# The last stage of a vision-transformer tower with a new order of work on every engine

**Trace summary.** How to read it: one execution, slowest core, us unless ns; L and a number is a source line. 1 busy time by engine, 2 the same in 40 slices (tenths; PEclk the granted TensorE clock), 3 DMA queues, 4 the chain that set the end, 5 groups by cost and what they waited for, 6 DMA issues and landing times. The chain is left out here.

```text
span 641.2 us, 25147 instructions
## 1 busy us (share of the span) xinstructions
PE 560.6 (87%) x10842; PEld 501.3 (78%) x10842; DVE 474.3 (74%) x1413; ACT 414.1 (65%) x760; POOL 31.1 (5%) x54
## 2 busy tenths in 40 slices
PE   2697768659999999999999897899999999975897
PEld 2465524549999999999999676789999888974786
DVE  2348878778999888888888798667777767653367
ACT  3173686368788888888887722467777774695440
POOL 0000000020100000000000000001011010011000
PEclk9998759669999999999999999799999999988799
DMA  9900410401111111111111300200000002000000
GB/s 211 328 12 2 148 55 2 100 4 50 39 48 47 39 47 47 47 47 47 38 47 49 116 3 1 65 2 4 4 4 3 3 4 76 2 1 1 1 17 22
DMA packets 37151, 28.58 MB, mean 45 GB/s; under 512 B 3728, under 2 KB 34113, under 8 KB 37089
## 3 DMA queue, kind: packets, MB, share of 16 engines
q1 hardware_dynamic: 35734, 26.79, 14.5%
q10 hardware_dynamic: 1354, 0.92, 0.7%
HBM read 16.01 MB, written 1.96 MB: 28 GB/s over the span
## 5 line engine op out<-in xcount | busy, mean ns | idle before, releaser
L1209 PE MATMUL moe_ps<-moe_xm,expert_halves 128*128 128x74 f16 x3072 | 120.1, 200 | 7.1 <-DVE moe_xm L1367 7.0
L1209 PEld LDWEIGHTS moe_ps<-moe_xm,expert_halves 128*128 128x128 f16 x3072 | 113.2, 99 | 8.2 <-DVE moe_xm L1367 6.5
L1296 ACT ACTIVATE moe_gates<-moe_ps,expert_scale 128x1184 f32<-128x1184 f32 x64 | 79.9, 1249 | 17.1 <-PE moe_ps L1223 16.4
L1217 PE MATMUL moe_ps<-moe_state,expert_halves 128*128 128x74 f16 x1984 | 76.9, 196 | 0.0
L1007 ACT COPY moe_ps<-expert_bias 128x1184 f32<-128x1184 f32 x64 | 73.5, 1149 | 2.1
L1217 PEld LDWEIGHTS moe_ps<-moe_state,expert_halves 128*128 128x128 f16 x1984 | 70.8, 97 | 0.0
L1376 DVE SCALAR_TENSOR_TENSOR moe_terms<-moe_gates 128x592 f32<-128x592 f32 x64 | 49.6, 774 | 6.7 <-ACT moe_gates L1296 1.8
L1223 PE MATMUL moe_ps<-moe_state,expert_halves 128*128 128x74 f16 x992 | 43.7, 196 | 0.0
L1385 DVE SCALAR_TENSOR_TENSOR moe_hf<-moe_gates 128x296 f32<-128x296 f32 x64 | 29.9, 468 | 17.7 <-ACT moe_gates L1304 17.7
L1304 ACT ACTIVATE moe_gates<-moe_gates 128x296 f32<-128x296 f32 x64 | 29.2, 457 | 14.2 <-DVE moe_gates L1379 14.2
L1223 PEld LDWEIGHTS moe_ps<-moe_state,expert_halves 128*128 128x128 f16 x992 | 37.5, 97 | 0.0
(11 more groups left out here) (395 smaller groups left out, 1289.4 us busy)
## 6 DMA issues: line engine op xcount, KB each, us to landing
hs<-moe_state SPq DMA_DIRECT2D x32, 148.0 KB, 2.2
moe_later<-moe_state SPq DMA_DIRECT2D x32, 148.0 KB, 2.2
front_region<-in_x_dram SPq DMA_DIRECT2D x6, 576.0 KB, 12.2
gates_f<-in_L_ffn_Wi_dram SPq DMA_DIRECT2D x1, 2048.0 KB, 21.1
gates_f<-in_L_ffn_Wh_dram SPq DMA_DIRECT2D x1, 2048.0 KB, 21.8
rel_pos_scores<-front_second SPq DMA_DIRECT2D x2, 528.0 KB, 3.4
front_second<-rel_pos_scores SPq DMA_DIRECT2D x8, 128.0 KB, 2.7
tail_w<-in_L_ffn_w_dram SPq DMA_DIRECT2D x2, 512.0 KB, 4.4
```

Of the source, the lines that this page charges most:

```text
L1209: last = nc.tensor.matmul(dst, wgt[0][:, ex, q, :], rhs[k], start=False, stop=False, skip_group_check=True)
L1217: nc.tensor.matmul(dst, wgt[1][:, ex, q, :], state[:, 1 - s, 0, ex, :], start=False, stop=False, skip_group_check=True)
L1296: nc.scalar.activation(gates[:, g, :, 0:G, :].rearrange("p e q n -> p e (q n)"), ps[:, g * EG:(g + 1) * EG, 0:G * N], ACT.Tanh, scale=scal ...
```

**Timings so far.**

- median of 3 runs: 640.57 us (639.63 to 642.0)
- the profiled execution: its own time, its span: 642.97 us, 641.2 us
- TensorE busy over the span: 560.6 us (87%)
- VectorE busy: 474.3 us (74%)
- ScalarE busy: 414.1 us (65%)
- GpSimd busy: 31.1 us (5%)
- mean granted TensorE clock: 0.936 of full speed

**Task.**

```python
# end of the thread attention, four threads k
th     = layernorm_k(x + [state_k, attention_k] @ w_beat[k])
h      = h + layernorm(x + concat_k(th) @ w_mix)     # norm gains and shifts folded into w_mix and a row
# mixture of experts on xf = layernorm(h): 8 experts, the best two, and one shared expert
scores = softmax(xf @ gate_w.T)
topk_w, topk_i = top_k(scores, 2);  topk_w = topk_w / (sum(topk_w) + 1e-20)
h1     = relu(einsum('th,ehf->tef', xf, w1) + b1)
eo     = einsum('tef,efh->teh', h1, w2) + b2
out    = h + einsum('te,teh->th', combine, eo) + relu(xf @ sw1 + sb1) @ sw2 + sb2
```

**Modification.** All of it lies in the last stage. (1) Every engine's calls are written in a new order, most of them tile by tile (or one first-layer matmul by one) where they went pair by pair. (2) GpSimd adds the shift row to the layer's inputs beforehand, into the tile `xe`, and the mix takes `xe`; the ten selector matmuls, the tile `first` and two of its fills go. The shift row is now made on all 128 partitions. (3) The experts of tiles 0 to 7 are chosen in one go, and those of tiles 8 and 9 in a second (before: 0 to 5, and 6 to 9); the first subtraction of the second group is put ahead of the first group's shares. (4) The last logits no longer come behind the first four second layers; these begin between first layers of the third and second pair. (5) ScalarE loads its table for the exponential with an idle call ahead of the last inputs' rows.

```diff
-            ROUTES = (range(0, 6), range(6, TILES))
+            ROUTES = (range(0, 8), range(8, TILES))
...
                 def _(pool):
+                    def with_shift(p):
+                        pool.wait_ge(S["shift_sb"], 1)
+                        at = slice(2 * p, 2 * p + 2)
+                        nc.gpsimd.tensor_tensor(xe[:, p * PAIR:(p + 1) * PAIR].rearrange("p (t d) -> p t d", d=D), x1[:, at, :],
+                                                shift_row[:].unsqueeze(1).to_broadcast([P, 2, D]), ALU.add).then_inc(F["shifted"], 1)
+                    for n in range(0, 5):
+                        with_shift(n)
+                    for n in range(0, 5):
+                        finish(n)
...
                 def _(pe):
-                            nc.tensor.matmul(mix_out(t), ident[:], x1[:, t, :], start=True, stop=False)
-                            nc.tensor.matmul(mix_out(t), first[:], shift_row[:], start=False, stop=False)
+                        nc.tensor.matmul(mix_out(t), ident[:], xe[:, t * P:(t + 1) * P], start=True, stop=False)
...
+                    def first_layer(n):
+                        p, e = firsts[n]
+                        if e == E:
+                            pe.wait_ge(F["xt"], p + 1)
+                        if n == 0:
+                            pe.wait_ge(s_thr, TILES)
+                            pe.wait_ge(F["w"], 64)
+                        if n >= 4 and n % 2 == 0:
+                            pe.wait_ge(F["h1_sb"], n - 2)
+                        nc.tensor.matmul(first_out(n), w1[:, e, :], xe[:, p * PAIR:(p + 1) * PAIR], start=True, stop=True).then_inc(F["h1"], 1)
...
+                    for n in range(8, 12):
+                        first_layer(n)
+                    second_layers(0)
+                    second_layers(1)
                     logits(2)
-                    first_layers(1, 6, NE)
                     inputs_turned(3)
-                    first_layers(2, 0, 3)
+                    second_layers(2)
                     logits(3)
-                    first_layers(2, 3, NE)
+                    first_layer(12)
+                    second_layers(3)
+                    for n in range(13, 16):
+                        first_layer(n)
                     inputs_turned(4)
-                    pe.wait_ge(s_mn, TILES)
-                    pe.wait_ge(S["tht_sb"], TILES)
-                    for i in range(4):
-                        second_layers(i)
+                    first_layer(16)
+                    first_layer(17)
                     logits(4)
...
+                    for n in range(18, 24):
+                        first_layer(n)
                     shares_turned(0)
+                    first_layer(24)
+                    first_layer(25)
+                    second_layers(4)
...
                 def _(act):
+                    input_root(4)
+                    exp_table()
+                    input_rows(4)
...
                 def _(v):
-                    best(0)
                     input_measure(4)
                     input_factors(4)
+                    shifted(0)
+                    best(0)
+                    shifted(1)
                     shares(0)
                     outputs(0)
                     best(1)
-                    shares(1)
-                    for p in range(1, PAIRS):
-                        outputs(p)
+                    outputs(1)
+                    base(0)
+                    outputs(2)
+                    outputs(3)
+                    base(1)
+                    shares(1)
+                    outputs(4)
...
+                    outputs(9)
+                    base(4)
```

More of the change, by code:

```diff
@@ L2136, in _, with finish @@
                     nc.gpsimd.memset(comb[:, :, E:NE], 1.0).then_inc(F["ones"], 1)
-                    for p, pair in enumerate(pairs):
-                        at = slice(pair.start, pair.stop)
-                        pool.wait_ge(s_mn, pair.stop)
+                    def with_shift(p):
[3 more added lines that the diff above has]
+                                                shift_row[:].unsqueeze(1).to_broadcast([P, 2, D]), ALU.add).then_inc(F["shifted"], 1)
+                    def finish(p):
+                        at = slice(2 * p, 2 * p + 2)
+                        pool.wait_ge(s_mn, 2 * p + 2)
                         nc.gpsimd.tensor_tensor(mixed[:, at, :], mixed[:, at, :], bn_rows[:, 0, :].unsqueeze(1).to_broadcast([P, 2, D]), ALU.mult).then_inc(F["scaled"], 1)
@@ L2142, in _, with beat @@
                         nc.gpsimd.tensor_tensor(resid[:, at, :], resid[:, at, :], mixed[:, at, :], ALU.add).then_inc(F["fin"], 1)
+                    for n in range(0, 5):
+                        with_shift(n)
+                    for n in range(0, 5):
+                        finish(n)
                 @block.tensor
                 def _(pe):
[L2146 to L2156, removed]
+                    def beat(t):
+                        if t >= 4:
+                            pe.wait_ge(s_thr, t - 3)
+                        at = (4 * t + 1) * B if t < TILES - 1 else 0
+                        cols = slice(at, at + P)
+                        for k in range(K):
+                            dst = ps[0:P, t % 4, k * P:(k + 1) * P]
+                            nc.tensor.matmul(dst, gbt[:, k, cols], wt[:, WB + 2 * k, :], start=True, stop=False)
+                            last = nc.tensor.matmul(dst, aot[:, k, cols], wt[:, WB + 2 * k + 1, :], start=False, stop=True)
+                        last.then_inc(S["beat"], 1)
@@ L2158, in shifts @@
                     def shifts():
                         for k in range(K):
-                            last = nc.tensor.matmul(ps[0:1, 7, 0:P], ncols[:, K + k:K + k + 1], wt[:, WM + k, :], start=(k == 0), stop=(k == K - 1))
+                            last = nc.tensor.matmul(ps[0:P, 7, 0:P], ncols[:, K + k:K + k + 1].to_broadcast([P, P]), wt[:, WM + k, :], start=(k == 0), stop=(k == K - 1))
                         last.then_inc(S["shift_mm"], 1)
[L2163 to L2170, removed]
@@ L2172, in mix, with constants, turned @@
-                    def mix(p):
+                    def constants():
+                        pe.wait_ge(F["const"], 16 * 6)
+                        nc.tensor.transpose(ps[:, 6, 0:E], gw[:], ident[0:E, 0:E])
+                        nc.tensor.transpose(ps[:, 6, 16:16 + NE], b1[:], ident[0:NE, 0:NE]).then_inc(F["wtp"], 1)
+                    def turned(t):
+                        pe.wait_ge(S["thn_a"], K * (t + 1))
+                        if t >= 2:
+                            pe.wait_ge(S["tht_sb"], t - 1)
+                        for k in range(K):
+                            last = nc.tensor.transpose(ps[:, 4 + t % 2, k * P:(k + 1) * P], th[:, K * t + k, :], ident[0:P, 0:P])
+                        last.then_inc(S["tht"], 1)
@@ L2173, in mix @@
+                    def mix(t):
+                        p = t // 2
+                        pe.wait_ge(F["wts"], 2)
+                        pe.wait_ge(F["shifted"], p + 1)
                         if p >= 2:
                             pe.wait_ge(s_mn, pairs[p - 2].stop)
-                        for t in pairs[p]:
-                            nc.tensor.matmul(mix_out(t), ident[:], x1[:, t, :], start=True, stop=False)
-                            nc.tensor.matmul(mix_out(t), first[:], shift_row[:], start=False, stop=False)
-                            pe.wait_ge(S["tht_sb"], t + 1)
-                            for k in range(K):
-                                last = nc.tensor.matmul(mix_out(t), tht[:, k, t * P:(t + 1) * P], wm[:, k, :], start=False, stop=(k == K - 1))
+                        nc.tensor.matmul(mix_out(t), ident[:], xe[:, t * P:(t + 1) * P], start=True, stop=False)
+                        pe.wait_ge(S["wm"], 1)
+                        pe.wait_ge(S["tht_sb"], t + 1)
+                        for k in range(K):
+                            last = nc.tensor.matmul(mix_out(t), tht[:, k, t * P:(t + 1) * P], wm[:, k, :], start=False, stop=(k == K - 1))
@@ L2197, in logits @@
                         last.then_inc(F["lg"], 1)
[L2199 to L2204, removed]
+                    def first_layer(n):
[8 more added lines that the diff above has]
+                        nc.tensor.matmul(first_out(n), w1[:, e, :], xe[:, p * PAIR:(p + 1) * PAIR], start=True, stop=True).then_inc(F["h1"], 1)
                     def second_layers(i):
                         half, t = passes[i]
+                        if i == 0:
+                            pe.wait_ge(s_mn, TILES)
+                            pe.wait_ge(S["tht_sb"], TILES)
                         pe.wait_ge(F["h1_sb"], NE * (t // 2) + 1 + HALF * (half + 1))
@@ L2215, in shares_turned @@
                     def shares_turned(p):
+                        pe.wait_ge(F["ones"], 1)
+                        pe.wait_ge(F["comb"], 1 if 2 * p < ROUTES[0].stop else 2)
                         if p >= 1:
```

(219 more changed lines are left out.)

101 lines of the change are left out of this document (40 added, 61 removed).

**Estimate beforehand.** In the last stage no engine is full; engines waiting for each other in written orders set the end. Waits 12, clock 3 and matmuls 2 make 17 us, less 4 for new waits: about 13 gained, 627 us, range 622 to 634.

**Effect.** Faster: a run takes 3.0% less time than it did.

The median fell from 640.47 us to 621.89 us (618.12 to 623.35, four runs): a ratio of 0.9698, with a 95% interval of 0.9648 to 0.9748. The profiled execution took 623.35 us, its span is 621.5 us, and its mean granted TensorE clock 0.944.

A forecast was written before the change was run, and what follows sets the result against it.

The forecast's parts named there:

- the price of the clock: Last stage, TensorE between 580 and 600 us: slow granted clock after its stops costs about 1.1 and 1.6 us, some 3 us.
- The second step: Last stage, TensorE: new order removes most of 12 us of waits, 8.3 before first layers and 3.7 before turning threads.
- the 4 us: Last stage: new short waits counted against the gain, from four banks and a choice over eight tiles, 4 us.
- The four banks: Last stage: four banks tie TensorE's second layers to VectorE's sums, one of two reasons for 4 us of new waits.
- VectorE's sums: Last stage: sums start about 12 us earlier and no longer pile up at the end, where 4.22 us were piled up.
- a choice over eight tiles: Last stage: it comes later than a choice over six, one of two reasons for 4 us of new short waits.
- The selector matmuls: Last stage: the change takes ten selector matmuls off TensorE, 0.22 us each, 2.2 us, counted as 2 in the sum.
- The way to the other side: Last stage: ScalarE's longer queue stops TensorE, clock stays 0.70 to 0.83 for 30 us or so, 642 us; slower 0.04.

**Why the prediction was too small.**

**The main cause.** The new order keeps TensorE fed, and so at full clock. In the last stage TensorE's waits fell from 13.4 to 2.6 us, the time lost to a slow clock behind them from about 5.5 us to none that the windows show while TensorE works, and 2.2 us of matmuls went; together 18.5 of the 18.7 us by which the stage shortened. That it is the waits and the clock was shown from both sides. In the kernel before, idle matmuls put into the waits, which left TensorE as long without useful work as it had been, kept the clock up and alone shortened the stage by 4.84 us. In the kernel after, the choice of experts put back in front of the last inputs brought one wait of 3.85 us and 3.35 us of slow clock, and the stage grew by 6.64 us.

**The direction was right, and so was the main mechanism; sizes were not.** The forecast said that TensorE's waits for ScalarE and the slow clock behind them cost the stage its time, and that the new order removes most of both. 627 us was forecast, with 622 to 634 as the range; 621.89 us was measured, just below it. The gain was 18.6 us and not 13.

**The step that failed: the price of the clock, the term that missed by most.** It was put at 3 us: busy time of two windows times the clock missing in each. It measured 5.4 to 5.5 us. The pricing went wrong twice. A third window was left out:

```profile
560.00:570.00 10.00, 6.31 (x40) 5.67 (x39) 7.42 (x42) 7.94 (x24) 2.15 (x3) 0.83 0.00 0
```

By the same rule it adds 1.1 us. And a window's mean clock also counts the time in which TensorE stood idle at full clock, while the slow part is where it worked: between 580 and 590 us all slow records stand behind the wait, from 584.19 us on. The same matmuls at either clock price it better. With idle matmuls in the waits of the kernel before, those behind the threads' waits took 1.5 us less, those behind the wait of 2.75 us 1.45 us less, and those behind the wait of 5.54 us 3.0 us less; that is 6 us in these three stretches, and 5.4 us over the whole stage. Part of this size is chance: the clock does not fall behind every wait of a length, as said at the end.

The Trainium skill, page "TensorE: Matmul & The Clock Gate", Part 1, says that the clock has two states, a throttled one of 1.2 GHz and one of 2.4 GHz which activity releases. This trace agrees: six records of one shape take 2.90 us behind the two long waits and 1.46 us in a stretch without waits, about half.

**The second step: the waits.** 12 us of waits were counted, most of them to go, and 4 us as coming back. Before, TensorE's idle time in the stage was 13.4 us, since two waits for copied shares (0.46 and 0.98 us) had been left out; after, only 2.6 us came back, and the longest was 0.95 us. So the net was 10.8 us and not 8: each of the two terms missed by 1.4 us, together 2.8 us, where the clock missed by 2.5. Neither reason given for the 4 us shows in the trace. The four banks were said to tie TensorE's second layers to VectorE's sums, but all five waits left are for ScalarE. And a choice over eight tiles was said to come later than one over six. It came earlier: the first shares were ready 55.94 us into the stage, against 63.68 us before (586.51 less 530.57, and 595.18 less 531.50), since VectorE could begin the choice 7.1 us earlier in the stage: its logits were there at 579.57 us (49.00 us in), and before at 587.63 us (56.13 us in).

**What the forecast did not see: an order that made three engines wait for each other.** It put TensorE's longest wait, 5.54 us, down to rectifies not yet done, which is what the row says. Why they were late stands in the chain: VectorE searched the best experts before it measured the last inputs, ScalarE waited for that and loaded its exponential's table, and the rectifies that TensorE needed were written behind these. With that choice moved back on VectorE and ScalarE, and nothing else, the kernel before took 635.35 us and the stage 4.86 us less (the wait shrank to 2.75 and 0.61 us); with the first four second layers put into the two waits still there, 630.7 us and 8.36 us less.

**The selector matmuls** were priced right as work, 2.2 us, but not as gain. Put back into the kernel after, with GpSimd's additions gone, they made the traced stage 1.18 us longer, as half of them fell into TensorE's waits.

**VectorE's sums** were to start 12 us earlier and no longer pile up; they start 16.4 us earlier. The 4.22 us of the last sums were no sign of a pile: the last sixteen sums take 4.23 us after as well, there behind a wait of 2.15 us for TensorE. The last sum came 2.04 us behind TensorE's last matmul before, and 1.87 us after, so what the earlier sums gave beyond TensorE's own gain is 0.2 us.

**The way to the other side**, in which all gains were lost, was that ScalarE's longer queue would stop TensorE often enough to keep the clock at 0.70 to 0.83 for 30 us. It did not come: in the windows from 560 to 610 us the clock is 1.00.

**What stays open.** The waits of 2.81 and 0.88 us for the threads' rows went as well, presumably by the rows taken tile by tile; no run takes that part alone. With the choice moved back and the second layers put into the waits, the old order still had a stage 10.3 us longer than the new one: 5.2 us of waits, 2.2 us of selector matmuls, and 2.7 us more, about what the slow clock behind the threads' wait cost there. Which of the remaining changes removed how much of it was not tried. Nor were the earlier load of the exponential's table and the new split of the choice, eight tiles and two, tried by themselves. The runs' effects do not add up to the whole: in the traces the early second layers were worth 3.5 us in the old order and 1.6 us in the new one.

**What to carry to other kernels.**

Where engines work strictly in written order, follow a long wait back along the chain until it leaves the releaser's own work: here a search and a table load that TensorE did not need yet stood ahead of two rectifies of 0.37 us each, and TensorE paid 5.54 us. Price a wait of TensorE with the slow clock behind it, by records of the same shape at either clock and not by a window's mean; one wait of 3.85 us with the slow clock behind it cost 6.6 us. Waits of up to 1.17 us showed no such price here, so ready work is best put where the waits are long.

**What the runs showed of the hardware.**

Matmuls whose results are thrown away kept TensorE's clock up: with 48 of them (10.7 us) in place of about as much waiting the granted clock was 1.00 in every window from 560 to 620 us, and the stage was 4.84 us shorter. And the clock did not fall behind each wait of the same length. With the choice moved back, two waits of 2.75 us stand 7.7 us apart in one execution, and the six records behind the first took 2.90 us, those behind the second 1.53 us. Behind the wait of 2.8 us for the threads' rows, with the same work ahead, the first four records took 0.66 us in the kernel before and 1.12 us in the one with second layers put into later waits. So in these traces a wait of that length sometimes cost the clock and sometimes did not, while waits of up to 1.17 us after work without a longer stop left it at full speed in all the runs here.
